# New engine orders for a convolution-attention kernel, with smaller pieces for one DMA and narrower filler matmuls

## The chip, the cores and the metric

The kernel runs on the 8 NeuronCores of one Trainium2 chip. Each core works on its own 4 of the 32 images and nothing is exchanged between cores. The metric is device time in microseconds (us) of the slowest core, median of several runs.

## The reference, cut to what matters

Two residual layers over images of 56 x 56 pixels with 96 channels. The first is an outlook attention: each pooled position of a 28 x 28 grid has nine softmax rows of nine weights for each of 12 heads, weighs the 3 x 3 patch of the projected image with them, and the results are folded back (added where patches overlap). The second is a depthwise 3 x 3 convolution whose weights are signs.

```python
def _L0_conv_ref(x, W_v, W_a, b_a, W_o, b_o):
    ...
    v = x @ W_v
    ...
    x_pool = x.reshape(b, h, STRIDE, w, STRIDE, c).mean(axis=(2, 4))
    a = x_pool @ W_a + b_a
    a = a.reshape(b, h * w, HEADS, KK, KK).transpose(0, 2, 1, 3, 4)
    a = jax.nn.softmax(a * scale, axis=-1)
    out = jnp.einsum('bnpqk,bnpkd->bnpqd', a, v_un)
    ...
    folded = folded.at[:, ii[:, :, None, None], jj[None, None, :, :], :].add(out)
    y = folded[:, PAD:PAD + hh, PAD:PAD + ww, :]
    return y @ W_o + b_o
...
x = x + _L0_conv_ref(_gn(x), L0_conv_W_v, L0_conv_W_a, L0_conv_b_a, L0_conv_W_o, L0_conv_b_o)
x = x + _L1_conv_ref(_gn(x), L1_conv_w)
```

`_gn` normalises each image by group means and variances.

## The kernel before, in words

**Images.** A core's four images are numbered 0 to 3, and the orders also know a number 4. Image 0 is shared out: its 12 heads ride along as extra partitions ("riders", four heads each) with images 1, 2 and 3, so the attention's heavy part runs three times on 128 partitions instead of four times on 96. Number 4 (`TAIL`) is image 0 again, when its second layer is done at the end.

**Halves.** Each image is worked in two halves (`h` 0 and 1) of 14 or 15 grid rows, in the order `HALVES`. A half needs: pooling (`pa`, `pb`), normalised pooled values (`pnorm`), nine logit matmuls (`log`) and their reads (`logr`), the softmax in three thirds (`max`, `sub`, `exp`, `sum`, `inv`, `up`, `mul`), and the split of the weights into two 16-bit parts: `high` writes part 0 into `parts[0]`, `low` writes the rest into `parts[1]`. DMAs on SP then move these parts to `stack[h]` (step `stack`, six DMAs each), where they are the matmul operand; for image 0 they go to HBM instead (step `stash`, three DMAs each), and later from there into the rider rows of a stack (step `xstack`, two DMAs: the first moves 12 rows of 27 pieces, which for half 0 are 23,490 bytes in one run). `parts` exists once: `high` of a half waits until part 0 of the half before has left it, `low` until part 1 has:

```python
after(eng, ("high", i, h, k // THIRDS), moved(*half_before(i, h), 1))
...
after(eng, *passes("mul", i, h, n), moved(*half_before(i, h), 0))
```

**Products.** For each of images 1, 2 and 3 there are 64 slots (32 for each half). A slot is: `bcast` (TensorE spreads stack rows over 128 partitions into PSUM), `product` (VectorE multiplies by the projected image, 128 x 784), and `add` (TensorE accumulates through the output weights). Where a step `pre` stands for the slot, GpSimd adds the product's two halves first and `add` needs one float32 matmul instead of two. Four classes of pixels follow each other in a half; after each ScalarE reads the sum out (`yout`), and TensorE starts the next class only then.

**Second layer.** For a strip of 8 rows, `ctr` or `pctr` and eight taps: on VectorE (`tap`), on GpSimd with ScalarE's help (`signed`, `ptap`), or on TensorE (`conv`, three rows of three taps, read by `join`). It needs the image's mean and variance (`ga1`, `sq1`, `gb1`, `norm1`) and the normalised copy (`rim`). `ow` is the projection of image 0's rider results (three float32 matmuls, two of them on 32 partitions), read by `oadd`. `out` and `store` write a strip.

**Orders.** Every engine runs a written list of steps (`SYNC`, `TENSOR`, `SCALAR`, `VECTOR`, `GPSIMD`) strictly in order, and each step waits by semaphores for what it needs. `kind:image.half.piece` names a step, and `-` a range. `either` and `shared` steps can stand in more than one engine's list. The side matmuls use two PSUM banks in turn, so each waits until the one two places before it was read. `warm` steps are matmuls without use that fill TensorE's waiting time.

Of the kernel before, what the change touches and what calls it, by code (L numbers as in the profile page):

```python
# [1327 lines left out]
```

## Time and profile before

| | |
|---|---|
| median of 3 runs | 510.51 us (508.51 to 511.71) |
| the profiled execution | 508.36 us |
| its span, slowest core (core 1) | 506.6 us |
| spans of the 8 cores | 501.5 to 506.6 us |
| busy: TensorE, VectorE, GpSimd, ScalarE | 471.8, 444.2, 369.3, 292.7 us |

The profile is one execution. PE is TensorE's matmul, PEld its weight load, DVE VectorE, ACT ScalarE, POOL GpSimd, SP the engine that issues the DMAs. A number such as L1203 is a line of the kernel. Times stand in us from the first instruction of the core.

### The profile page before, as it was taken

The page shows a single profiled execution, that of the slowest core. Times are in us where ns is not written, and L with a number is a line of the kernel's source. Part 1 is how long each engine was busy: PE and PEld are TensorE (multiplying, and loading weights), DVE is VectorE, ACT ScalarE, POOL GpSimd, SP SyncE. Part 2 cuts the span into 40 slices and gives each one's busy share as a digit, 9 for nine tenths or more (in the row PEclk, how much of TensorE's full clock was granted, in tenths as well). Part 3 has the DMA queues.
Part 4 walks back from the last instruction along what each step waited for, and adds up shares of the span by engine and source line. Part 5 has one row for each costly group of instructions (what it writes and reads, how often), then busy time and mean ns, then how long its engine had stood idle before and what let it go on. Part 6 is the DMA issues. An engine that isn't in the chain of part 4 may idle for free.

```text
span 506.6 us, 6134 instructions; the slowest of 8 cores (501.5 to 506.6 us)
## 1 busy us (share of the span) xinstructions
PE 471.8 (93%) x1882; PEld 262.8 (52%) x1882; DVE 444.2 (88%) x502; ACT 292.7 (58%) x445; POOL 369.3 (73%) x314
## 2 busy tenths in 40 slices
PE   4999888899999999999799997999999999999993
PEld 3856764455454555555455554555556554334552
DVE  4379989999999999999999996999999999845691
ACT  5889977727787747744471506132227532447784
POOL 5267987699879967998859987665659844244896
PEclk9999999999999999999999998999999999856997
DMA  8513375403855432042320460047200000000122
GB/s 194 139 37 108 81 184 132 120 0 56 99 67 117 69 95 56 0 42 25 86 53 1 96 126 24 14 51 147 34 16 14 16 28 27 1 15 6 49 83 68
DMA packets 23528, 32.60 MB, mean 64 GB/s; under 512 B 3336, under 2 KB 22080, under 8 KB 23424
## 3 DMA queue, kind: packets, MB, share of 16 engines
q1 hardware_dynamic: 23496, 32.21, 30.5%
q8 instruction: 15, 0.25, 0.2%
q14 instruction: 17, 0.14, 0.1%
HBM read 11.82 MB, written 9.49 MB: 42 GB/s over the span
## 4 chain that ended last, share of the span: by engine, by line
PE 58%; POOL 11%; DVE 10%; issue 9%; ACT 5%; SPq 3%; DMA 3%; POOLq 0%; DVEq 0%; ACTq 0%
PE acc L1203 24%; PE bc L1185 11%; POOL home L875 5%; DVE prod L1089 4%; PE side L1161 4%; PE side L1243 3%; PE acc L1201 3%; PE bc L1230 3%; POOL att L594 3%; DMA stack<-part 2%; PE side L1240 2%; POOL att L586 2%; PE side L1169 2%; PE bc L1161 1%; PE side L1134 1%
## 5 line engine op out<-in xcount | busy, mean ns | idle before, releaser
L1203 PE MATMUL acc<-prod,wo 128*128 128x392 f32 x522 | 195.1, 496 | 1.0 <-POOL prod L868 1.0
L1089 DVE TENSOR_TENSOR prod<-bc,VAL 128x784 f32<-128x784 f32 x192 | 180.8, 962 | 8.1 <-PE bc L1185 5.9
L868 POOL TENSOR_TENSOR prod<-prod 128x392 f32<-128x392 f32 x123 | 127.0, 1045 | 61.2 <-DVE prod L1089 60.8
L1203 PEld LDWEIGHTS acc<-prod,wo 128*128 128x128 f32 x522 | 96.4, 190 | 59.2 <-issue 11.2
L1185 PE MATMUL bc<-stack,sel 128*128 128x392 f16 x432 | 100.1, 338 | 6.3 <-DVE prod L1089 4.5
L1099 DVE SCALAR_TENSOR_TENSOR strip<-XP,taps,strip 96x448 f32<-96x448 f32 x105 | 71.4, 680 | 12.7 <-ACT strip L990 11.6
L1185 PEld LDWEIGHTS bc<-stack,sel 128*128 128x128 f16 x432 | 40.7, 99 | 71.8 <-issue 31.5
L603 POOL TENSOR_TENSOR part<-att,part 108x1260 f16<-108x1260 f32 (+3 forms) x24 | 60.0, 2512 | 7.1 <-DMA stack<-part 3.0
L875 POOL TENSOR_TENSOR home<-home,signed 96x448 f32<-96x448 f32 x40 | 45.3, 1135 | 16.4 <-ACT signed L1005 8.8
L625 ACT ACTIVATE part<-att 108x1260 f16<-108x1260 f32 (+1 forms) x18 | 43.0, 2406 | 22.5 <-DMA stack<-part 10.4
L616 ACT ACTIVATE att<-side,ba 108x392 f32<-108x392 f32 (+1 forms) x42 | 39.7, 985 | 26.8 <-PE side L1161 23.4
L586 POOL TENSOR_TENSOR att<-att,top 108x1260 f32<-108x1260 f32 (+3 forms) x29 | 54.4, 1896 | 0.5 <-DVE top L1064 0.3
L594 POOL TENSOR_TENSOR att<-att,top 108x1260 f32<-108x1260 f32 (+3 forms) x25 | 46.5, 1873 | 4.8 <-ACT top L968 4.6
L1161 PE MATMUL side<-pooled,wa 96*108 96x392 f32 (+1 forms) x108 | 44.0, 511 | 2.9 <-DVE VAL L627 1.1
L974 ACT ACTIVATE home<-acc,bo 128x392 f32<-128x392 f32 x24 | 14.8, 617 | 42.3 <-PE acc L1203 42.1
L963 ACT ACTIVATE att<-att 108x1260 f32<-108x1260 f32 (+1 forms) x24 | 29.3, 1220 | 10.9 <-POOL att L586 10.8
L1070 DVE TENSOR_REDUCE top<-att 108x140 f32<-108x1260 f32 (+1 forms) x24 | 33.5, 1400 | 1.4 <-ACT att L963 1.3
L1064 DVE TENSOR_REDUCE top<-att 108x140 f32<-108x1260 f32 (+1 forms) x24 | 33.0, 1407 | 0.8 <-ACT att L616 0.8
L1255 PEld LDWEIGHTS acc<-idn 96*96 96x96 f32 x260 | 29.1, 170 | 4.4 <-issue 4.4
L1255 PE MATMUL acc<-idn 96*96 96x112 f32 x260 | 31.1, 267 | 0.0
L1169 PE MATMUL side<-XN,wv 96*96 96x392 f32 (+1 forms) x64 | 27.0, 522 | 3.2 <-ACT VAL L625 0.9
L1134 PE MATMUL side<-idn,tok_in 112*96 112x112 f32 x140 | 22.4, 300 | 7.4 <-DMA tok_in<-in_x 6.0
(120 smaller groups left out, 611.8 us busy)
## 6 DMA issues: line engine op xcount, KB each, us to landing
...
```

What stands on the lines that cost most here:

```text
L586: ins.tensor_tensor(att[b][:, c, :], att[b][:, c, :], over_taps(top[b][:, c]), ALU.subtract).then_inc(done(engine, step), 1)
L594: ins.tensor_tensor(att[b][:, c, :], att[b][:, c, :], over_taps(top[b][:, c]), ALU.mult).then_inc(done(engine, step), 1)
L603: ins.tensor_tensor(low, a4(i, h)[:, :, r], high, ALU.subtract).then_inc(done(engine, step), 1)
L625: ins = nc.scalar.activation(to, source, ACT.Identity)
L868: nc.gpsimd.tensor_tensor(p[:, 0, :], p[:, 0, :], p[:, 1, :], ALU.add).then_inc(done("gpsimd", ("pre",)), 1)
L875: nc.gpsimd.tensor_tensor(y, y, signed[:, pool_taps.index((i, part, n)) % 2, :, :], ALU.add).then_inc(done("gpsimd", ("ptap",)), 1)
L1089: nc.vector.tensor_tensor(prod[:, slot_no(i, g) % PRODUCTS, :, :].rearrange("c a (i j) -> c a i j", j=WIN), b, v, ALU.mult).then_inc(done( ...
L1099: nc.vector.scalar_tensor_tensor(home(i)[:, rows_of_strip(part), :] if last else y, around(i, part, t), sg[:, t:t + 1], y, ALU.mult, ALU.a ...
L1161: nc.tensor.matmul(bank[0:QN, 0:ROWS[h] * WIN], wa[:, k, :, :], pooled[:, 0:ROWS[h], :], start=True, stop=True).then_inc(done("tensor", (" ...
L1185: last = nc.tensor.matmul(banks(i, g)[0:LANES, a, 0:UNIT], sel[:, which, :], stack[h][:, qi, ki * TAPS + kj, si:si + HALF, sj:sj + WIN], s ...
L1203: last = nc.tensor.matmul(acc[0:LANES, 0:UNIT], wo[:, :], prod[:, slot_no(i, g) % PRODUCTS, a, :], start=False, stop=s == LAST[c] and a == ...
L1255: nc.tensor.matmul(bank[0:CH, 0:moving.shape[-1]], idn[0:CH, 0:CH], moving, start=True, stop=True).then_inc(done("tensor", ("warm",)), 1)
```

## The change

Three edits. All five orders are written anew: the same steps, apart from 9 more fillers ahead of the first slot, 9 instead of 3 fillers after the last one, and 120 instead of 123 `pre` steps; some softmax steps, reads and copies change engine. The main DMA of `xstack` gets a limit on its last dimension, so that a row of half 0 goes as three pieces of 7,830 bytes. The fillers after the last slot are 112 columns wide instead of 196. The projections `ow` stay as they are. The lines of the orders that are spoken of here, and the code:

```diff
 SYNC = """
-load:0.6 load:0.1 load:0.5 load:0.3 load:0.2 load:0.4 load:0.0 setup:0.0 load:1.1 load:1.6 load:1.5 setup:0.1
...
-vstash:0.1 xstack:1.0.1 stack:1.0.0-1 xval:1.1 stash:0.1.0 load:4.3 stash:0.1.1 xstack:1.1.0-1 load:4.6 stack:1.1.0-1
-xval:2.0 xstack:2.0.1 xstack:2.0.0 stack:2.0.0-1 xstack:2.1.1 xstack:2.1.0 xval:2.1 stack:2.1.0-1 stack:3.0.1
-xstack:3.0.1 xstack:3.0.0 stack:3.0.0 store:1.0 xval:3.0 store:1.1-2 xstack:3.1.0 stack:3.1.0 xval:3.1 stack:3.1.1
...
+load:0.1-3 load:0.6 load:0.5 load:0.0 load:0.4 setup:0.1 load:1.1-2 load:1.5 setup:0.0 load:1.3 load:1.0 load:1.4
...
+xstack:1.0.0-1 stack:1.0.0-1 load:4.0 xval:1.1 load:4.3 load:4.2 stash:0.1.0-1 xstack:1.1.0-1 stack:1.1.0-1
+xstack:2.0.0-1 xval:2.0 stack:2.0.0-1 xstack:2.1.0-1 xval:2.1 stack:2.1.0-1 xstack:3.0.1 xstack:3.0.0 stack:3.0.1
+stack:3.0.0 xval:3.0 store:1.0-2 xstack:3.1.0-1 stack:3.1.0 xval:3.1 stack:3.1.1 store:1.3-6 store:2.0 store:2.2
...
 TENSOR = """
-in:0.6 in:0.1 in:0.5 in:0.2 in:0.0 in:0.3-4 in:1.1 ga0:0 warm:0.0-1 in:1.5-6 warm:0.2-15 gb0:0 warm:0.16-17 in:1.4
...
-bcast:3.58-59 add:3.56-57 bcast:3.60 out:2.4 add:3.58-59 bcast:3.61-62 addb:3.59 bcast:3.63 add:3.60-63 warm:3.0 ga1:3
-ow:4.5-6 warm:3.1 gb1:3 ow:4.3 out:2.6 warm:3.2 ow:4.4 conv:3.3.0 ga1:4 conv:3.3.1 out:3.4 conv:3.1.0 gb1:4 conv:3.1.1
...
+in:0.1-2 in:0.5 in:0.0 in:0.3 in:0.6 in:0.4 in:1.1 ga0:0 warm:0.0-1 in:1.5 in:1.2 warm:0.2-18 gb0:0 in:1.4 in:1.0
...
+bcast:3.60-61 add:3.57-59 bcast:3.62-63 addb:3.59 add:3.60 out:2.4 add:3.61-63 warm:3.0-3 ga1:3 ow:4.5-6 warm:3.4-6
+gb1:3 warm:3.7-8 ow:4.4 ow:4.3 out:2.6 conv:3.1.0 conv:3.3.0 ga1:4 conv:3.1.1-2 out:3.0 conv:3.3.1 gb1:4 conv:3.3.2
...
 SCALAR = """
...
-exp:0.1.0 logr:1.1.8 exp:0.1.2 exp:0.1.1 logr:1.1.2 up:0.1.0 high:0.1.0 up:0.1.1-2 high:0.1.2 high:0.1.1 logr:1.1.5
-pnorm:2.0 logr:1.1.7 inr:3.3 yout:1.0.0 logr:2.0.0 logr:2.0.8 exp:1.1.1 logr:2.0.5 exp:1.1.2 up:1.1.1 exp:1.1.0
-high:1.1.1 up:1.1.2 logr:2.0.7 up:1.1.0 logr:2.0.2 high:1.1.2 yout:1.0.1 logr:2.0.4 inr:3.6 high:1.1.0 ga0r:3 sq0:3.1
...
-up:3.1.2 Vr:3.0.1 yout:2.0.3 normed:3.1 up:3.1.1 ctr:1.1 outr:1.0 high:3.1.1 yout:2.1.0 ctr:1.2 outr:1.1 high:3.1.2
...
-sq1:3.1 sq1:3.0 oadd:4.5-6 gb1r:3 ctr:3.4 oadd:4.3 pctr:3.5 signed:3.2.0 pctr:3.2 signed:3.2.1 outr:2.6 oadd:4.4
-signed:3.2.2 ctr:3.0 signed:3.2.3-4 ga1r:4 sq1:4.1 signed:3.2.5 sq1:4.0 signed:3.2.6 outr:3.4 signed:3.2.7 ctr:3.6
...
+logr:1.1.5 high:0.1.1 inr:3.3 logr:1.1.7 pnorm:2.0 high:0.1.0 exp:1.1.1-2 up:1.1.1 inr:3.2 ga0r:3 sq0:3.1 up:0.1.2
+sq0:3.0 yout:1.0.0 exp:1.1.0 high:0.1.2 up:1.1.2 up:1.1.0 logr:2.0.0 logr:2.0.2-3 logr:2.0.7 high:1.1.0 yout:1.0.1
...
+exp:3.1.2 up:3.1.1 yout:2.0.3 up:3.1.0 Vr:3.0.2 normed:3.1 up:3.1.2 ctr:1.1 high:3.1.1 high:3.1.0 yout:2.1.0
...
+yout:3.1.2 ctr:2.5 outr:2.4 yout:3.1.3 ga1r:3 sq1:3.1 ctr:2.6 sq1:3.0 oadd:4.5-6 gb1r:3 ctr:3.4 oadd:4.4 ctr:3.0
+signed:3.2.0 pctr:3.2 pctr:3.5 signed:3.2.1 outr:2.6 signed:3.2.2 oadd:4.3 signed:3.2.3-5 ga1r:4 signed:3.2.6 sq1:4.1
...
 VECTOR = """
...
+product:1.5 max:1.1.2 product:1.6-7 sum:1.1.1 product:1.8 inv:1.1.1 product:1.9-10 sum:1.1.2 product:1.11-12 max:1.1.0
+inv:0.1.2 product:1.13-14 mul:0.1.6 product:1.15-16 sum:1.1.0 inv:1.1.2 inv:1.1.0 product:1.17 mul:1.1.0 product:1.18
+logr:2.0.8 product:1.19-22 high:1.1.1 product:1.23 high:1.1.2 product:1.24-25 low:1.1.6 product:1.26 logr:2.0.4
...
 GPSIMD = """
...
+mul:1.1.3 pre:1.9 low:0.1.3 sub:1.1.0 pre:1.14-15 low:0.1.6 mul:1.1.6 pre:1.18-22 low:1.1.3 low:1.1.0 pre:1.26 pb:2.1
...
-                sp.dma_start(to[:, :, 0:n], kept[:, :, 0:n]).then_inc(riders_stacked[h][p], DMAS)
+                sp.dma_start(to[:, :, 0:n], kept[:, :, 0:n],
+                             max_dma_last_dim=2 * KK * n).then_inc(riders_stacked[h][p], DMAS)
...
-                bank = free_bank(3) if i else acc
+                bank, moving = free_bank(3) if i else acc, idn[0:CH, 0:TP]
                 if i:

                     after(pe, ("product", i, BODY - 1))
-                    moving = wa[:, :, :, :].rearrange("c k q n -> c (k q n)")[:, 0:UNIT // 2]
```

## Rows read from the trace of the kernel before

**Rows 1.** Spans and mean granted clock of two cores.

```profile
core 1: 506.6 us, clock 0.963
...
core 4: 505.3 us, clock 0.970
```

**Rows 2.** Core 1 by stage, cut at each half's first product: busy us (instructions), clock, DMA.

```profile
99.90:165.80 65.90, 63.77 (x230) 33.67 (x229) 64.79 (x59) 44.04 (x56) 57.00 (x31) 1.00 0.46 70
165.80:224.30 58.50, 57.82 (x208) 31.18 (x207) 57.29 (x55) 37.98 (x40) 49.30 (x33) 1.00 0.24 46
224.30:284.60 60.30, 56.26 (x205) 30.32 (x204) 59.52 (x62) 27.70 (x38) 50.30 (x39) 1.00 0.25 42
284.60:335.50 50.90, 48.01 (x179) 25.99 (x178) 46.31 (x62) 16.48 (x23) 37.98 (x29) 0.97 0.29 61
...
379.70:432.90 53.20, 53.16 (x224) 29.53 (x222) 50.63 (x68) 25.01 (x42) 35.92 (x35) 1.00 0.07 20
432.90:506.60 73.70, 64.60 (x186) 29.76 (x186) 44.40 (x66) 46.59 (x88) 42.19 (x46) 0.77 0.13 38
```

**Rows 3.** Timeline: `stack:3.0.1`, `xstack`, `stack:3.0.0` issued; `high:3.1.1` on ACT; PE's next class.

```profile
282.47 0.78 SPq L732 DMA_DIRECT2D stack<-part  x1
...
288.54 1.82 SPq L762 DMA_DIRECT2D stack<-part_stash  x1
...
291.75 0.80 SPq L732 DMA_DIRECT2D stack<-part  x1
...
305.50 2.01 ACT L625 ACTIVATE part<-att 108x1008 f16<-108x1008 f32 x1 [10.36 <-DMA stack<-part]
...
308.14 0.99 PE L1201 MATMUL acc<-home,idn 96*128 96x392 f32 x2 [2.54 <-ACT home L974]
```

**Rows 4.** Groups of DVE by line: sum, inverse, high, logit read, tap; mean ns after the comma.

```profile
L1070 DVE TENSOR_REDUCE top<-att 108x140 f32<-108x1260 f32 (+1 forms) x24 | 33.5, 1400 | 1.4 <-ACT att L963 1.3
L1076 DVE RECIPROCAL top<-top 108x140 f32<-108x140 f32 (+1 forms) x24 | 23.4, 982 | 0.1
L627 DVE CAST part<-att 108x1260 f16<-108x1260 f32 x6 | 11.5, 1920 | 1.0 <-POOL att L594 0.8 <-DVE att L594 0.2
L618 DVE TENSOR_SCALAR att<-side,ba 108x392 f32<-108x392 f32 (+1 forms) x12 | 11.0, 927 | 0.4 <-PE side L1161 0.3
L1099 DVE SCALAR_TENSOR_TENSOR strip<-XP,taps,strip 96x448 f32<-96x448 f32 x105 | 71.4, 680 | 12.7 <-ACT strip L990 11.6
```

**Rows 5.** Chain of waits: eight matmul instructions of `add`, four float32 matmuls, in a row.

```profile
143.37 2.64 PE acc L1203 x8
```

**Rows 6.** Timeline: `stash:0.1.0` issued, `exp:1.1.0`, `product:1.22`, `low:1.1.3` on POOL, `low:1.1.0` on DVE.

```profile
120.13 2.67 SPq L746 DMA_DIRECT2D part_stash<-part  x3
...
131.14 1.25 ACT L963 ACTIVATE att<-att 108x1260 f32<-108x1260 f32 x1
...
140.01 0.98 DVE L1089 TENSOR_TENSOR prod<-bc,VAL 128x784 f32<-128x784 f32 x1
...
141.13 2.64 POOL L603 TENSOR_TENSOR part<-att,part 108x1008 f16<-108x1008 f32 x1 [1.36 <-DMA part_stash<-part]
...
148.46 3.94 DVE L603 TENSOR_TENSOR part<-att,part 108x1260 f16<-108x1260 f32 x1
```

**Rows 7.** The start: the fillers ahead of `gb0:0` (chain of waits), `normed:0.0`.

```profile
17.00 3.63 PE acc L1255 x28
...
22.48 1.15 DVE L620 TENSOR_SCALAR XN<-XP,stats 96x1680 f32<-96x1680 f32 x1 [5.86 <-POOL stats L847]
```

**Rows 8.** The end: core 1's clock, `ptap:3.2.5`, `conv` at both clocks.

```profile
442.00:446.00 4.00, 4.00 (x9) 1.53 (x7) 0.90 (x2) 0.98 (x4) 0.74 (x3) 0.50 0.01 4
...
464.93 1.13 POOL L875 TENSOR_TENSOR home<-home,signed 96x448 f32<-96x448 f32 x1 [4.05 <-ACT signed L1005]
...
457.34 4.69 PE L1230 MATMUL bc<-XP,diag 96*96 96x448 f32 x6
...
467.46 2.42 PE L1230 MATMUL bc<-XP,diag 96*96 96x448 f32 x6
```

More of the change, by code:

```diff
@@ L141 @@
+out:4.2 out:4.1 out:2.5 out:4.6 out:4.5
 """
 SCALAR = """
[L143 to L146 removed]
@@ L157 @@
-logr:3.0.4 high:2.1.1 exp:3.0.1 yout:1.1.2 exp:3.0.0 exp:3.0.2 up:3.0.1 yout:1.1.3 Vr:2.1.0 up:3.0.2 up:3.0.0 Vr:2.1.2
-ga1r:1 sq1:1.0 up:2.1.2 sq1:1.1 high:2.1.2 gb1r:1 rim:1.0 ctr:1.0 logr:3.1.0 yout:2.0.0 logr:3.1.7 high:3.0.1
-high:3.0.0 logr:3.1.1-2 normed:3.0 yout:2.0.1 exp:3.1.0 yout:2.0.2 exp:3.1.2 up:3.1.0 exp:3.1.1 Vr:3.0.0 Vr:3.0.2
-up:3.1.2 Vr:3.0.1 yout:2.0.3 normed:3.1 up:3.1.1 ctr:1.1 outr:1.0 high:3.1.1 yout:2.1.0 ctr:1.2 outr:1.1 high:3.1.2
-high:3.1.0 ctr:1.3 yout:2.1.1 outr:1.2 yout:2.1.2 ctr:1.4 Vr:3.1.0 yout:2.1.3 ga1r:2 sq1:2.1 sq1:2.0 ctr:1.5 gb1r:2
@@ new lines @@
+Vr:2.1.1 Vr:2.1.3 normed:3.0 Vr:2.1.2 ga1r:1 sq1:1.0-1 logr:3.1.4 logr:3.1.3 logr:3.1.7 logr:3.1.1 high:3.0.1
+logr:3.1.5 yout:2.0.0 gb1r:1 rim:1.1 ctr:1.0 logr:3.1.6 logr:3.1.2 yout:2.0.1 logr:3.1.8 exp:3.1.0-1 yout:2.0.2
+exp:3.1.2 up:3.1.1 yout:2.0.3 up:3.1.0 Vr:3.0.2 normed:3.1 up:3.1.2 ctr:1.1 high:3.1.1 high:3.1.0 yout:2.1.0
+high:3.1.2 outr:1.0 ctr:1.2 outr:1.1 yout:2.1.1 ctr:1.3 outr:1.2 yout:2.1.2 Vr:3.1.0 yout:2.1.3 Vr:3.1.3 ga1r:2
+sq1:2.1 sq1:2.0 Vr:3.1.2 gb1r:2 ctr:1.4 outr:1.3 yout:3.0.0 Vr:3.1.1 ctr:1.5 outr:1.4 yout:3.0.1 ctr:1.6 yout:3.0.2
@@ L211 @@
-tap:4.0.3 tap:4.4.2 tap:4.0.4 tap:4.4.3 tap:4.0.5 tap:4.4.4 tap:4.0.6 tap:4.4.5 tap:4.0.7 tap:4.4.6-7 tap:4.6.0-7
+pa:0.0 pb:0.0 normed:0.0 logr:0.0.0-1 logr:0.0.4 logr:0.0.6-7 pb:1.0 max:0.0.1 max:0.0.0 sub:0.0.5 Vr:0.0.2 sub:0.0.3
+Vr:0.0.3 max:0.0.2 sub:0.0.7 sum:0.0.1 Vr:0.0.1 inv:0.0.1 sum:0.0.0 sum:0.0.2 inv:0.0.0 inv:0.0.2 mul:0.0.1 high:0.0.1
+mul:0.0.7 mul:0.0.6 high:0.0.0 max:1.0.0 max:1.0.2 low:0.0.1 sub:1.0.6 Vr:1.0.0 sub:1.0.0 max:1.0.1 sub:1.0.2
+high:0.0.2 Vr:1.0.1 low:0.0.6 sum:1.0.2 low:0.0.8 inv:1.0.2 sum:1.0.0 Vr:0.1.2 inv:1.0.0 sum:1.0.1 mul:1.0.2 inv:1.0.1
@@ new lines @@
+normed:1.1 mul:1.0.3 high:1.0.0 logr:0.1.1 low:1.0.2 low:1.0.8 low:1.0.4-5 low:1.0.1 low:1.0.6 max:0.1.0-2 sub:0.1.0
+sum:0.1.1 logr:1.1.8 sum:0.1.0 inv:0.1.1 inv:0.1.0 product:1.0 sum:0.1.2 product:1.1-3 pb:2.0 product:1.4 max:1.1.1
+product:1.5 max:1.1.2 product:1.6-7 sum:1.1.1 product:1.8 inv:1.1.1 product:1.9-10 sum:1.1.2 product:1.11-12 max:1.1.0
+inv:0.1.2 product:1.13-14 mul:0.1.6 product:1.15-16 sum:1.1.0 inv:1.1.2 inv:1.1.0 product:1.17 mul:1.1.0 product:1.18
+logr:2.0.8 product:1.19-22 high:1.1.1 product:1.23 high:1.1.2 product:1.24-25 low:1.1.6 product:1.26 logr:2.0.4
@@ new lines @@
+max:3.0.2 product:1.61-62 sum:3.0.0 product:1.63 inv:3.0.0 product:2.0 sum:3.0.2 product:2.1 inv:3.0.2 sum:3.0.1
+product:2.2 inv:3.0.1 inv:2.1.2 mul:3.0.3 product:2.3-5 high:2.1.2 product:2.6-8 logr:3.1.0 product:2.9-12 high:3.0.2
+product:2.13-14 high:3.0.0 product:2.15 rim:1.0 product:2.16-17 tap:1.0.0 product:2.18-19 tap:1.0.1 product:2.20
+tap:1.0.2 product:2.21-22 tap:1.0.3 product:2.23 tap:1.0.4-5 max:3.1.0 product:2.24 max:3.1.1 product:2.25-26
+max:3.1.2 product:2.27-29 sum:3.1.1 product:2.30 inv:3.1.1 product:2.31-32 sum:3.1.0 product:2.33-34 inv:3.1.0
@@ new lines @@
+Vr:3.0.1 product:2.35 Vr:3.0.0 sum:3.1.2 product:2.36 inv:3.1.2 Vr:3.0.3 tap:1.0.6 product:2.37-39 tap:1.0.7
+product:2.40 tap:1.1.0 product:2.41 tap:1.1.1 product:2.42-43 tap:1.1.2 product:2.44 tap:1.1.3 product:2.45 tap:1.1.4
+product:2.46 tap:1.1.5 product:2.47 tap:1.1.6 product:2.48 tap:1.1.7 product:2.49 tap:1.2.0 product:2.50 tap:1.2.1
+product:2.51-52 tap:1.2.2 product:2.53 tap:1.2.3 product:2.54 tap:1.2.4 product:2.55 tap:1.2.5 product:2.56 tap:1.2.6
+product:2.57-58 tap:1.2.7 product:2.59-60 low:3.1.6 product:2.61 tap:1.3.0 product:2.62-63 tap:1.3.1 product:3.0
```

217 lines of the change are left out of this document (99 added, 118 removed).

## The prediction

> **What bounds the kernel now.** I read the spans of the cores first, since the metric is the slowest core. Core 1 ends last, 1.3 us behind core 4, and at the lower mean clock [rows 1]. All cores do the same work, so what sets core 1 apart is its clock, and I keep 1.3 us as a term of its own.
>
> Next I cut core 1's span at the first product of each half [rows 2]. In the first and third row VectorE is busy for all but about 1 us of the stage (64.79 of 65.90, 59.52 of 60.30). In the second, TensorE and VectorE are both within 1.3 us of the 58.50. In the last half TensorE has 53.16 of 53.20. So a microsecond taken from VectorE in image 1's first or image 2's first half is worth about one; a microsecond put on TensorE in image 1's second or image 3's second half costs about one. Two stretches have room: the fourth row, where TensorE has 48.01 and VectorE 46.31 of 50.90, and the tail, where VectorE has 44.4 and GpSimd 42.19 of 73.70.
>
> The timeline of the fourth row says why it has room [rows 3]: `high:3.1.1` stands ahead of `yout:2.1.0` on ScalarE and waits 10.36 us for the last piece of the first half's stack, which lands 305.50 − 282.47 = 23.0 us after the first issue. `yout` is late by that, TensorE waits 2.54 us, and VectorE starves behind it. That is the "late landing".
>
> **The body, stage by stage.** I count what each engine's list has between two halves' first products, before and after, and price the difference by the group means on VectorE: a sum 1.40, an inverse 0.98, a cast of `high` 1.92, a logit read 0.93, a tap 0.68 [rows 4]. A dropped `pre` costs TensorE one more float32 matmul: eight instructions, four float32 matmuls, took 2.64, so 0.66 each [rows 5]. Value copies and reads that pass between engines cancel over the body where I don't name them.
>
> Image 1, first half: VectorE loses a `low` (3.94 for the one shown [rows 6]), a logit read, a sum and an inverse, and gets two casts: −3.94 + 3.84 − 0.93 − 1.40 − 0.98 = −3.4; a pooling half and a value copy come in, about 1 together by the nearest rows: **−2.4**. Second half: two `pre` fewer, +1.32 on a TensorE with 0.7 to spare: **+0.6**. Image 2, first half: four logit reads, a sum, an inverse and a tap leave, two casts come: −3.72 + 3.84 − 1.40 − 0.98 − 0.68 = **−2.9**. Second half: five taps leave (−3.40), a sum, an inverse and a `low` come (2.38 and about 2.0, up to 3.94), so +1.0 on VectorE; against it stands the stall. SP now issues both `xstack` pairs of image 3 ahead of the whole stack; before, they stood between its parts and took the queue from 288.54 to 291.75 [rows 3], so the landing can come 3.2 earlier, about 20 us after the first issue. But ScalarE now makes two casts instead of one ahead of `yout:2.1.0`, 2.0 more. TensorE's wait goes from 2.54 to 1.3: **−0.6** in all, and what is late next is the second cast. Image 3: one and three `pre` fewer, **+0.7** and **+2.0**. Sum of the body: −2.6.
>
> The price of the cut pieces has no row. The `xstack` pairs took about 3 us of SP and lie off the path when they are issued first; I take 0, with −3.2 and +3.2 (the whole shift of the landing, gained again or lost) as its ends. The Trainium skill speaks against the cut: *DMA: Bandwidth & Descriptors*, section "Rules for kernel authors", advises to coalesce many small transfers into a large one. It also says there, in the section "Why a DMA increments its semaphore by 16 and not by 1", that the number of engines of a transfer is the largest up to 16 that divides its outermost dimension, so 12 rows would use 12 engines, cut or not. By that the cut spreads nothing, and the time would be rival P below; no row here shows the engines of one transfer.
>
> **The stash of image 0, a wait that is added.** Before, `stash:0.1.0` was issued at 120.13 and part 1 had landed at 141.13, when `low:1.1.3` on GpSimd could start, after 1.36 of waiting: 21.0 us for both parts [rows 6]. In the new order ScalarE does `high:0.1.2` only after two squarings, `yout:1.0.0` and `exp:1.1.0`; that exponential started at 131.14 before and may move up a little. So the stash is issued at about 130, its first part lands half of 21 later, 140.5, its second at 151. VectorE now carries `high:1.1.1` behind `product:1.22`. That product ended at 140.99; without the sum, the inverse and the logit read VectorE is there at 137.7, and waits 2.8 for the first part. Then come `product:1.23`, another cast and two products; `low:1.1.6` is reached at about 147, and would wait 3.7 for the second part. Behind these waits stand all products of class four, so TensorE waits too. Together 6.2 at most; 0 at least, if the exponential comes 6 earlier and the transfers, with less beside them (a load stood between the two stashes), take less. I take **+2.5**: the first wait is near certain, the second hangs on the transfer. `low:1.1.3` on GpSimd holds `pre:1.26` back too, which costs TensorE at most one 0.66.
>
> **The start.** Three more fillers stand ahead of `gb0:0`: 28 instructions, 14 fillers, took 3.63, so 0.26 each [rows 7]: **+0.7**. SP issues the weights later; VectorE waits 5.86 for the statistics ahead of `normed:0.0` [rows 7], which covers up to seven late issues of under 0.8 [rows 3]. Bounds 0 to +2, the latter if the group matrix is among the last to land.
>
> **The tail.** GpSimd's chain of `ptap` waits 4.05 for ScalarE's `signed:3.2.5`, which stood behind `ga1r:4` and `sq1:4.1` [rows 8]; now `signed:3.2.3-5` come first and that gap goes. But `ga1:4` on TensorE stands behind two row sets of `conv` instead of one, so what is late next is image 0's statistics: one set is 2.42 at full clock and 4.69 at half [rows 8], and with the reads between them about 3.2 and 6.3. I take half of the gap, **−2.0**, with −4.05 and +2.3 (6.3 − 4.05) as ends. Three more taps and two joins on VectorE hide in its 29 us of idleness [rows 2]; the fillers are nine of 112 columns instead of three of 196 and fill waiting time.
>
> **The clock.** In core 1 TensorE was at 0.50, its lower level of 1.2 GHz, between 442 and 446 us while busy for 4.00 of 4.00 us [rows 8]. The Trainium skill says of this (*TensorE: Matmul & The Clock Gate*, section "What's actually happening") that throttled is the default and activity releases it; here a busy engine stayed throttled for that while. I take it that the slowest core of the new kernel doesn't lose as much as core 1: **−1.3**, with 0 as the other end.
>
> **Sum.** The profiled execution was 508.36, 1.76 over its span, and 2.15 under the median of 510.51. 508.36 − 1.3 + 0.7 − 2.6 + 2.5 − 2.0 = 505.7; with 2.15 added, **508**.
>
> **The rivals.** What a measurement of this kernel can tell from no change is about 1%, so 505.4 and 515.6 are the marks.
>
> C, the stalls vanish wholly: no stash wait, no wait at `yout:2.1.0` (another −1.3), the tail wins 4.05: 508.36 − 1.3 + 0.7 − 2.6 − 1.3 − 4.05 + 2.15 = 502. For it: TensorE and VectorE both have room where it happens [rows 2]. Against: ScalarE's new order for the stash.
>
> E, the whole stash wait falls on VectorE, 6.2 instead of 2.5: 511.5. For it: VectorE is the bound of just that stage. Against: the 21.0 held a load between.
>
> P, the pieces and the order don't bring the landing forward, or the second cast is what counts: TensorE waits 4.5 (2.54 + 2.0) instead of 1.3 ahead of image 2's second class: 511. It decides once the landing stays at 23 us.
>
> S, the slower one: the clock falls right after the last product on the slowest core, as core 1's did. The two conv sets ahead of `ga1:4` then run at half clock, 6.3 instead of 3.2, GpSimd's chain waits for image 0's statistics instead of for `signed`, and the tail loses 2.3; the 1.3 is not won. 508.36 + 0.7 − 2.6 + 2.5 + 2.3 + 2.15 = 513.4. It decides when the fall comes before the first conv set. For it: [rows 8]. Against: more fillers keep TensorE busy there.
>
> **How the numbers follow.** Forecast 0.40, C 0.24, E 0.16, P 0.10, S 0.10. The range goes from C to a little above S, 502 to 515, where E and P with a late start (+2) or with each other end too; some 0.2 of the chance, at the outer sides of C and S, is left out. Faster by over 1%: C and a small part of the forecast, 0.27. Slower by over 1%: S or E with another of them, 0.11. Within 1%: 0.62.
>
> **What the profile would show.** The first stage near 63.5 and the third near 57.4; `high:3.1.1` waiting some 3 us less than 10.36, and TensorE about 1 us ahead of `yout:2.1.0`'s class; `high:1.1.1` on VectorE with a DMA as releaser for about 2.5 us; `ptap:3.2.5` with no 4 us gap; `normed:0.0` within 1 us of 22.48. The prediction is wrong if the stash holds VectorE for over 5 us, if the landing still takes 23 us, or if the tail, now 73.7, is not shorter.

## The result and the profile after

The new kernel took 504.31 us (502.82 to 504.79, four runs) against 510.41 for the kernel before: a ratio of 0.9878, interval 0.9841 to 0.9916. The forecast was 508 in a range of 502 to 515.
```profile
core 0: 499.7 us, clock 0.985
...
core 2: 503.0 us, clock 0.986
```

To see where the time went I cut all eight cores at the first product of each half and after the last `add`, and take the median over the cores, in us:

| stage | forecast | before | after | difference |
|---|---|---|---|---|
| start | +0.7 | 100.0 | 102.0 | +2.0 |
| image 1, first half (stash wait in it) | +0.1 | 65.8 | 70.6 | +4.8 |
| image 1, second half | +0.6 | 58.5 | 58.0 | -0.5 |
| image 2, first half | -2.9 | 62.0 | 58.0 | -4.0 |
| image 2, second half | -0.6 | 51.3 | 49.5 | -1.8 |
| image 3, first half | +0.7 | 44.2 | 45.2 | +1.0 |
| image 3, second half | +2.0 | 55.4 | 56.7 | +1.3 |
| tail | -2.0 | 66.2 | 61.0 | -5.2 |

The differences sum to -2.4 (the median span went from 504.2 to 501.3). The slowest span of these two executions fell by 3.6, from 506.6 to 503.0, and the rest of the 6.1 us lies between executions: the profiled one was 2.05 below the median of its kernel before, and 0.48 above it after. The time is that of the slowest core, and the tail took 64.9 to 71.5 us from core to core before, 61.0 or 61.1 on each after. The windows of core 2, answering to [rows 2] (columns: window, length, then PE, PEld, DVE, ACT, POOL busy, clock, DMA share, GB/s):

```profile
104.40:175.00 70.60, 65.60 (x230) 34.44 (x230) 64.00 (x60) 38.93 (x53) 59.53 (x32) 0.98 0.48 70
...
233.10:290.90 57.80, 56.11 (x204) 30.09 (x203) 51.64 (x55) 28.39 (x42) 50.12 (x38) 1.00 0.29 46
290.90:340.10 49.20, 48.22 (x184) 25.67 (x183) 48.68 (x61) 15.94 (x21) 39.43 (x31) 1.00 0.31 65
...
441.90:503.00 61.10, 51.82 (x195) 25.98 (x193) 44.93 (x68) 45.78 (x86) 39.81 (x44) 0.91 0.15 45
```

In the first row neither TensorE nor VectorE fills the stage: 5.0 and 6.6 us are idle. In the second, VectorE has room (51.64 of 57.80) and TensorE, at 56.11, has become the bound.

Two timelines of core 2 answer to [rows 6] and [rows 3]. First the stash: SP's issue, two casts of `high` on VectorE, a `bcast` on TensorE, `low:1.1.3` and `low:1.1.0` on GpSimd with `pre:1.26` behind, and TensorE's `add:1.26-27`.

```profile
134.22 6.67 SPq L747 DMA_DIRECT2D part_stash<-part  x6
...
144.55 2.33 DVE L628 CAST part<-att 108x1008 f16<-108x1008 f32 x1
...
147.68 1.44 DVE L628 CAST part<-att 108x1260 f16<-108x1260 f32 x1
...
147.82 0.52 PE L1187 MATMUL bc<-stack,sel 128*128 128x392 f16 x2 [1.44 <-DVE prod L1091]
...
151.81 7.94 POOL L604 TENSOR_TENSOR part<-att,part 108x1008 f16<-108x1008 f32 x2 [5.88 <-DMA part_stash<-part]
159.71 1.01 POOL L870 TENSOR_TENSOR prod<-prod 128x392 f32<-128x392 f32 x1
...
160.78 2.35 PE L1205 MATMUL acc<-prod,wo 128*128 128x392 f32 x4 [2.19 <-POOL prod L870]
```

VectorE's casts show no DMA as releaser: by 144.55 the first part had landed. The wait sits on GpSimd, 5.88 us for the second part, and TensorE gets it through `pre:1.26`: 2.08 to 2.71 us on five cores, 0.90 to 0.93 on cores 0, 1 and 4. The clock falls there, at 157 to 162 us, on all cores but core 0. A second wait of TensorE, 1.44 here and 1.42 to 1.44 on every core, is for the product that stands behind VectorE's first cast. Then the late landing: SP's first `xstack` and `stack:3.0.1` issues, the two casts on ScalarE, `yout:2.1.0`, and TensorE's next class.

```profile
288.05 0.30 SPq L763 DMA_DIRECT2D stack<-part_stash  x1
...
289.52 0.80 SPq L733 DMA_DIRECT2D stack<-part  x1
...
308.92 4.52 ACT L626 ACTIVATE part<-att 108x1008 f16<-108x1008 f32 x2 [2.84 <-DMA stack<-part]
313.34 0.61 ACT L976 ACTIVATE home<-acc,bo 128x392 f32<-128x392 f32 x1
...
314.07 0.97 PE L1203 MATMUL acc<-home,idn 96*128 96x392 f32 x2
```

The landing takes 308.92 - 289.52 = 19.4 us instead of 23.0 (19.0 to 20.5 over the cores, 22.8 to 24.0 before), ScalarE waits 2.84 instead of 10.36, and TensorE's class has no wait in its row. Before, it waited 2.34 to 3.52 us there, and the clock fell on all eight cores at 309 to 315 us; after, it falls on none. The start answers to [rows 7]; first the chain of waits, then VectorE's timeline:

```profile
17.70 6.35 PE acc L1255 x34
```

```profile
25.97 1.15 DVE L621 TENSOR_SCALAR XN<-XP,stats 96x1680 f32<-96x1680 f32 x1 [5.30 <-POOL stats L849]
```

Seventeen fillers took 6.35 us here, 0.37 each, not 0.26. Core 2 is the slowest in this: the other cores took 4.1 to 5.5 us, and the fourteen took 3.8 to 4.9 before. The granted clock was 1.00 in this stretch on every core, before and after. And the tail, answering to [rows 8]: a window with the clock, then GpSimd's timeline, `ptap:3.2.0` to `ptap:3.2.6` in one row and `ptap:3.2.7`.

```profile
442.00:446.00 4.00, 3.89 (x17) 1.73 (x16) 3.00 (x6) 3.42 (x8) 0.00 (x0) 1.00 0.00 0
```

```profile
454.70 8.80 POOL L877 TENSOR_TENSOR home<-home,signed 96x448 f32<-96x448 f32 x7 [3.41 <-ACT home L999]
464.37 1.13 POOL L877 TENSOR_TENSOR home<-home,signed 96x448 f32<-96x448 f32 x1 [0.86 <-ACT signed L1007]
```

The 4.05 before `ptap:3.2.5` is gone. The granted clock stays at its upper level, 2.4 GHz, through the tail until 490 us on every core. Before, it fell on all eight: on core 1 at 439, on the others at 449 to 455, and core 2 shows what TensorE did ahead of it:

```profile
446.00:450.00 4.00, 2.71 (x11) 1.19 (x11) 3.09 (x5) 2.83 (x6) 1.05 (x2) 1.00 0.01 4
450.00:458.00 8.00, 8.00 (x15) 2.99 (x14) 5.91 (x11) 4.52 (x10) 5.65 (x5) 0.57 0.07 22
```

It stood idle for 1.3 of 4 us, then worked the next 8 us at 0.57.

### The profile page after: what moved, and what is told of

It is laid out like the page before. It is cut to its first block, busy times and chain, and to the rows that moved or that the text cites. A ratio compares the mean times of both kernels' runs of the same rounds, so it can differ in the third digit from the quotient of the medians.

```text
span 503.0 us, 6199 instructions; the slowest of 8 cores (499.7 to 503.0 us)
## 1 busy us (share of the span) xinstructions
PE 469.4 (93%) x1918; PEld 265.2 (53%) x1918; DVE 444.5 (88%) x501; ACT 289.3 (58%) x445; POOL 368.1 (73%) x312
## 4 chain that ended last, share of the span: by engine, by line
PE 53%; POOL 15%; DVE 10%; issue 7%; ACT 7%; DMA 5%; SPq 2%; POOLq 0%; DVEq 0%; ACTq 0%
PE acc L1205 24%; PE bc L1187 10%; POOL home L877 7%; PE side L1163 4%; PE acc L1203 3%; PE side L1171 3%; DVE prod L1091 3%; POOL part L604 3%; DMA part_stash<-part 2%; PE side L1136 2%; POOL prod L870 2%; ACT att L617 2%; DVE top L1066 2%; PE acc L1255 2%; POOL att L595 2%
## 5 line engine op out<-in xcount | busy, mean ns | idle before, releaser
L1205 PE MATMUL acc<-prod,wo 128*128 128x392 f32 x528 | 197.1, 496 | 3.6 <-POOL prod L870 3.6
L870 POOL TENSOR_TENSOR prod<-prod 128x392 f32<-128x392 f32 x120 | 124.9, 1053 | 57.5 <-DVE prod L1091 57.3
L1187 PE MATMUL bc<-stack,sel 128*128 128x392 f16 x432 | 99.7, 336 | 4.0 <-DVE prod L1091 3.4
L604 POOL TENSOR_TENSOR part<-att,part 108x1260 f16<-108x1260 f32 (+3 forms) x24 | 61.6, 2582 | 9.4 <-DMA part_stash<-part 5.9
L617 ACT ACTIVATE att<-side,ba 108x392 f32<-108x392 f32 (+1 forms) x47 | 44.2, 982 | 31.7 <-PE side L1163 29.7
L1163 PE MATMUL side<-pooled,wa 96*108 96x392 f32 (+1 forms) x108 | 45.9, 521 | 2.0 <-ACT att L617 0.7
L626 ACT ACTIVATE part<-att 108x1260 f16<-108x1260 f32 (+1 forms) x15 | 36.2, 2421 | 5.9 <-DMA stack<-part 2.8
L1255 PEld LDWEIGHTS acc<-idn 96*96 96x96 f32 x278 | 33.5, 182 | 4.5 <-issue 4.5
L1255 PE MATMUL acc<-idn 96*96 96x112 f32 x278 | 35.5, 281 | 0.0
L1136 PE MATMUL side<-idn,tok_in 112*96 112x112 f32 x140 | 24.2, 316 | 7.7 <-DMA tok_in<-in_x 6.7
```

The source lines that it names most:

```text
L604: ins.tensor_tensor(low, a4(i, h)[:, :, r], high, ALU.subtract).then_inc(done(engine, step), 1)
L617: ins = nc.scalar.activation(to, source, ACT.Identity, scale=1.0 if scale is None else scale, bias=bias)
L870: nc.gpsimd.tensor_tensor(p[:, 0, :], p[:, 0, :], p[:, 1, :], ALU.add).then_inc(done("gpsimd", ("pre",)), 1)
L1163: nc.tensor.matmul(bank[0:QN, 0:ROWS[h] * WIN], wa[:, k, :, :], pooled[:, 0:ROWS[h], :], start=True, stop=True).then_inc(done("tensor", (" ...
L1187: last = nc.tensor.matmul(banks(i, g)[0:LANES, a, 0:UNIT], sel[:, which, :], stack[h][:, qi, ki * TAPS + kj, si:si + HALF, sj:sj + WIN], s ...
L1205: last = nc.tensor.matmul(acc[0:LANES, 0:UNIT], wo[:, :], prod[:, slot_no(i, g) % PRODUCTS, a, :], start=False, stop=s == LAST[c] and a == ...
```

## The experiments

All are the new kernel with the edit shown, but for the one that starts from the kernel before. Ratios are against the kernel before (the new one's is 0.9878).

**The rider rows in one piece.**

```diff
-                sp.dma_start(to[:, :, 0:n], kept[:, :, 0:n],
-                             max_dma_last_dim=2 * KK * n).then_inc(...)
+                sp.dma_start(to[:, :, 0:n], kept[:, :, 0:n]).then_inc(...)
```

> The new kernel without the limit on the last dimension, so the 23,490-byte rider rows go in one run again. My theory (the order of the issues moved the landing, the cut is worth nothing): the time stays within 1 us of the new kernel's 504.3, and image 2's second half stays at 49.2 to 50.3 us with the first stack landing some 19.4 us after its first issue, as in the new kernel. Rival (the cut is what brought the landing forward): the landing comes at 22 us or later, TensorE waits about 3 us ahead of image 2's second class, and the time is near 507.

504.03 us, ratio 0.9891 (0.9861 to 0.9921); the stack lands 18.9 to 20.4 us after its first issue, and image 2's second half takes 49.6. The cut is worth nothing that can be measured, either way. The advice of the Trainium skill that the prediction weighed (*DMA: Bandwidth & Descriptors*, "Rules for kernel authors") is to coalesce many small transfers into one large; the cut changes the pieces inside one transfer, so no run here tests that advice.

**SP's old place for the rider rows.** This edit ran twice, the first time alone:

```diff
-... xstack:3.0.1 xstack:3.0.0 stack:3.0.1 stack:3.0.0
+... stack:3.0.1 xstack:3.0.1 xstack:3.0.0 stack:3.0.0
```

> The new kernel with SP's old place for image 3's rider rows: both xstack pairs between the first and the second part of the first half's stack. Theory (the issues in between cost the landing about 3 us): the stack lands 22 to 23 us after its first issue instead of 19.4, high:3.1.1 waits 5 to 6 us instead of 2.8, TensorE waits 2 to 3 us ahead of image 2's second class, and image 2's second half takes 51.5 to 52.5 us instead of 49.5; time 506 to 507. Rival (SP starts the stack earlier by what the xstacks no longer take ahead of it, so the landing of the whole is the same): the stage stays within 0.5 us of 49.5.

Its four runs took 507.76, 529.59, 563.38 and 793.81 us, and in the profiled one, the last of these, the clock was near 0.56 on every core, so nothing could be compared. The same edit went into the last run, with a second one far away in the tail:

```diff
 TENSOR
-gb1:3 warm:3.7-8 ow:4.4 ow:4.3 out:2.6 conv:3.1.0
+gb1:3 warm:3.7-8 ow:4.3 out:2.6 ow:4.4 conv:3.1.0
 SCALAR
-ctr:3.4 oadd:4.4 ctr:3.0 signed:3.2.0 pctr:3.2 pctr:3.5 signed:3.2.1 outr:2.6 signed:3.2.2 oadd:4.3
+ctr:3.4 signed:3.2.0 pctr:3.2 oadd:4.3 pctr:3.5 signed:3.2.1 outr:2.6 oadd:4.4 ctr:3.0 signed:3.2.2
```

> The new kernel with two edits in stages far apart, each read in its own stage. First, both xstack pairs of image 3 stand again between the two parts of the first half's stack. Theory (the issues between cost the landing 3 us): high:3.1.1 waits 5 to 6 us instead of 2.8 and image 2's second half takes 51.5 to 52.5 us instead of 49.5; rival: within 0.5 us of 49.5. Second, the sequence ow:4.3, out:2.6, ow:4.4 with the read of ow:4.3 behind signed:3.2.0 and pctr:3.2, so TensorE waits about 1.5 us for it, as in the kernel before. Theory (that wait lets the clock fall near 450 us): the clock falls between 450 and 460 us on most cores, a conv row set behind it takes 4.7 us, and the tail takes 64 to 66 us; rival (the wait alone costs its length): no fall before 485 us, tail 62 to 63.

514.76 us, ratio 1.0074 (1.0050 to 1.0098): slower than the kernel before. The landing, on core 4 (SP's first issue, ScalarE's casts, TensorE's class):

```profile
287.06 0.78 SPq L732 DMA_DIRECT2D stack<-part  x1
...
310.21 4.46 ACT L625 ACTIVATE part<-att 108x1008 f16<-108x1008 f32 x2 [5.12 <-DMA stack<-part]
...
315.29 0.97 PE L1202 MATMUL acc<-home,idn 96*128 96x392 f32 x2 [2.07 <-ACT home L975]
```

23.2 us again (23.0 to 24.0 over the cores), 5.12 of waiting, and TensorE's 2.07 back. The stage takes 53.0 against 49.5: on six cores the clock falls behind that wait, at 312 to 317 us, and the two without that fall took 51.4 and 51.6. So the order of SP's issues, not the size of the pieces, moved the landing. The wait in the tail, on core 2 (timeline of `ow:4.4` and of two rows of `conv:3.1.0`, then the windows around):

```profile
453.55 1.81 PE L1241 MATMUL side<-home,unride 128*96 128x448 f32 x2 [2.29 <-ACT home L983]
...
458.51 1.81 PE L1228 MATMUL bc<-home,idn 96*96 96x448 f32 x2
460.12 3.46 PE L1231 MATMUL bc<-XP,diag 96*96 96x448 f32 x6
```

```profile
448.00:452.00 4.00, 3.26 (x13) 1.30 (x11) 3.80 (x6) 1.23 (x3) 1.48 (x6) 0.99 0.00 0
452.00:462.00 10.00, 8.45 (x11) 2.87 (x12) 2.54 (x5) 5.72 (x13) 3.48 (x4) 0.50 0.06 17
```

The clock falls on all eight cores at 452 to 457, and the tail takes 67.8 against 61.0: a wait of 2.29 us, with the fall, costs 6.8. That is more than the 64 to 66 that I expected for a wait of 1.5; the `conv` row took 3.46 and not 4.7, as the clock rose within it.

**The same sequence without the late read.** An earlier try had the same order on TensorE and read `ow:4.3` at once, ahead of `signed:3.2.0`:

```diff
 SCALAR
-ctr:3.4 oadd:4.4 ctr:3.0 signed:3.2.0 ... outr:2.6 signed:3.2.2 oadd:4.3
+ctr:3.4 oadd:4.3 signed:3.2.0 ... outr:2.6 oadd:4.4 ctr:3.0 signed:3.2.2
```

> The new kernel with the projections ow of image 0 in the old sequence: ow:4.3, out:2.6, ow:4.4, read in that sequence, so ow:4.4 waits for the read of ow:4.3 again. All nine fillers stay. Theory (this wait of TensorE, some 1.3 us, is what lets the clock fall near 450 us on all cores of the kernel before): the fall is back on most cores between 450 and 462 us and the tail takes 62.5 to 65 us. Rival (the fall comes from something else in the old tail, as the place of the conv row sets): no fall before 485 us, tail 61 to 62.

506.13 us, ratio 0.9917 (0.9880 to 0.9953), tail 61.6, no fall before 491 us. Taken alone that looks like the rival, but the row of `ow:4.4` on core 2 shows that the wait it was to bring was 0.22 long:

```profile
451.37 0.99 PE L1241 MATMUL side<-home,unride 128*96 128x448 f32 x2 [0.22 <-ACT home L983]
```

So it stands beside the run above as the same sequence without the wait; in the tail the two differ only in the place of that read. The run above has a tail longer by 6.2. Of this the wait is 2.1, and some 4.2 stand in the four groups of matmuls behind it, which took 1.81, 3.30, 1.81 and 3.46 us there and 0.99, 1.74, 0.99 and 2.42 here: an estimate from these rows.

**The old fillers, and the new ones alone.**

```diff
 TENSOR (new kernel; 196 columns each)
-warm:3.0-3 ga1:3 ow:4.5-6 warm:3.4-6 gb1:3 warm:3.7-8 ow:4.4
+warm:3.0 ga1:3 ow:4.5-6 warm:3.1 gb1:3 warm:3.2 ow:4.4
```

> The new kernel with the three fillers of 196 columns after the last slot, in the old places, instead of nine of 112. Theory (the fillers keep TensorE's clock at its upper level through the statistics of image 3): without them the clock falls at about 450 us on all cores, as in the kernel before, the conv row sets take 4.7 instead of 2.4 us, and the tail grows from 61.0 to 64 to 66 us, the time from 504.3 to about 508. Rival (the order of signed strips and conv row sets did it): no core's clock falls before 485 us or the fall costs nothing, the tail stays within 1 us of 61.0.

Ratio 0.9875 (0.9795 to 0.9956), from two of four runs; the median of all four is 508.10. In the profile seven cores have a tail of 60.7 to 60.8 and no fall before 490 us, so the theory is wrong for them. Core 0 fell at 444 and needed 72.1; in the two runs of four that the comparison leaves out, one and two cores took 509 to 513 us.

```diff
 TENSOR (kernel before; 112 columns each)
-warm:3.0 ga1:3 ow:4.5-6 warm:3.1 gb1:3 ow:4.3 out:2.6 warm:3.2 ow:4.4
+warm:3.0-3 ga1:3 ow:4.5-6 warm:3.4-6 gb1:3 ow:4.3 out:2.6 warm:3.7-8 ow:4.4
```

> The kernel before with nine fillers of 112 columns after the last slot, in the new places, instead of three of 196; nothing else changed. Theory (the fillers prevent the early fall that only some cores have, the new order prevents the fall near 450 us that all have): no core falls before 448 us, the tail is 64 to 65 us on every core, and the slowest core is 506 to 508 us instead of 510. Rival (the fillers hold the clock throughout): no fall before 480 us, tail near 62, time 505 to 506. Third (they do nothing): tails of 65 to 71.5 us as before, time 510.

508.23 us, ratio 0.9972 (0.9945 to 0.9998). No core falls before 448, all fall between 448 and 452, behind this wait (core 2), and the tail takes 65.2, but 67.3 to 68.9 on three cores, where 64 to 65 was expected on all:

```profile
448.31 0.99 PE L1240 MATMUL side<-home,unride 128*96 128x448 f32 x2 [1.47 <-ACT home L982]
```

Whether the fillers end the early fall, more runs can tell. Core 1, which had it, stands at a mean clock of 0.963, the other cores of that execution at 0.970 and more. In the 25 runs of the kernel before that this ratio rests on, 36 of 200 cores stand at 0.965 or less; in the eight with the nine fillers, none of 64. With the old fillers in the new order it was 3 of 32 cores. Fillers of another number and of another width came together, so which of the two counts is not shown.

**ScalarE's old order in the tail.**

```diff
 SCALAR
-signed:3.2.3-5 ga1r:4 signed:3.2.6 sq1:4.1 signed:3.2.7 sq1:4.0
+signed:3.2.3-4 ga1r:4 sq1:4.1 signed:3.2.5 sq1:4.0 signed:3.2.6-7
```

> The new kernel with ScalarE's old order in the tail: signed:3.2.5 behind ga1r:4 and sq1:4.1 again, signed:3.2.6 behind sq1:4.0. Theory (the new place of the signed strips is worth some 2 to 3 us of the tail): ptap:3.2.5 waits 2.5 to 3 us again, the tail takes 63 to 64 us instead of 61.0, and the time is 506 to 507.5. Rival (the clock is the whole gain, GpSimd's chain takes it up elsewhere): the tail stays within 0.7 us of 61.0.

507.41 us, ratio 0.9948 (0.9919 to 0.9977), tail 63.7 (63.0 to 66.1). GpSimd's gap ahead of `ptap:3.2.5` is back, and TensorE waits further on, for ScalarE's normalised copy of image 0 (core 0):

```profile
464.07 1.13 POOL L877 TENSOR_TENSOR home<-home,signed 96x448 f32<-96x448 f32 x1 [3.02 <-ACT signed L1007]
...
474.05 0.99 PE L1229 MATMUL bc<-home,idn 96*96 96x448 f32 x2 [2.20 <-ACT att L706]
```

That wait is 2.2 us on all eight cores, and the clock falls on all of them there, at 470 to 475 us. So what the old order costs is not GpSimd's gap alone.

**Without pre:1.26.**

```diff
 GPSIMD
-low:1.1.3 low:1.1.0 pre:1.26 pb:2.1
+low:1.1.3 low:1.1.0 pb:2.1
```

> The new kernel without pre:1.26 on GpSimd (its add takes one float32 matmul more, 0.66 us). Theory (the stash's late second part holds low:1.1.3 on GpSimd, and only pre:1.26 behind it hands that on to TensorE and VectorE): the waits of 2.2 us before add:1.26 and 2.7 us before product:1.30 go, the fall of the clock at about 158 us goes with them on most cores, and image 1's first half takes 67 to 68.5 us instead of 70.6; time 501.5 to 503. Rival (the stage is held by VectorE's own longer steps): it stays at 70 us or more, with 0.7 us added on TensorE.

Image 1's first half takes 68.4, and no core's clock falls near 158 us, where seven did. By the other runs it is the fall that this saves: in the seven kernels that leave this stage as it is in the new kernel, 13 cores have no fall in it and took 66.6 to 68.8 us (median 68.2) with `pre:1.26` in place, the other 43 took 67.8 to 72.5 (median 70.9). On core 2 `low:1.1.3` waits as before, and the adds have no wait in their row:

```profile
149.08 7.86 POOL L604 TENSOR_TENSOR part<-att,part 108x1008 f16<-108x1008 f32 x2 [5.83 <-DMA part_stash<-part]
...
156.88 2.13 PE L1205 MATMUL acc<-prod,wo 128*128 128x392 f32 x6
```

Yet the time is 504.52, ratio 0.9891 (0.9846 to 0.9937), and not the 501.5 to 503 that I expected. Over the runs the median core gains 1.1 us (499.5 against 500.6), the slowest only 0.5 (502.1 against 502.6).

**The stash earlier, twice.** First the last third's inverse, multiplication, `high` and `low`:

```diff
 VECTOR
-product:1.1-3 pb:2.0 ... product:1.6-7 ... max:1.1.0 inv:0.1.2 product:1.13-14 mul:0.1.6 product:1.15-16
+product:1.1-2 inv:0.1.2 product:1.3 pb:2.0 ... product:1.6 mul:0.1.6 product:1.7 ... max:1.1.0 product:1.13-16
 SCALAR
-inr:3.3 logr:1.1.7 ... up:1.1.1 inr:3.2 ga0r:3 sq0:3.1 up:0.1.2 sq0:3.0 yout:1.0.0 exp:1.1.0 high:0.1.2
+inr:3.3 up:0.1.2 logr:1.1.7 ... up:1.1.1 high:0.1.2 inr:3.2 ga0r:3 sq0:3.1 sq0:3.0 yout:1.0.0 exp:1.1.0
 GPSIMD
-sub:1.1.0 pre:1.14-15 low:0.1.6 mul:1.1.6
+sub:1.1.0 low:0.1.6 pre:1.14-15 mul:1.1.6
```

> The new kernel with the last third of image 0's second half earlier: its inverse, multiplication and high cast, and the last low on GpSimd, so the stash is issued some 10 us (first part) and 5 us (second part) earlier. Theory (image 1's first half is long, 70.6 us, because low:1.1.3 on GpSimd waits 5.9 us for the stash's second part and holds pre:1.26 and so add:1.26 and the products behind it): that wait is gone, the stage takes 66.5 to 67.5 us, and the time is 500 to 501. Rival (the stage is bound by the work of VectorE and TensorE, both 66 us busy, and the wait is cover): the stage stays within 1 us of 70.6 and the time within 1 us of 504.3.

And once by less, with `low:0.1.6` in its place:

```diff
 VECTOR
-product:1.9-10 sum:1.1.2 product:1.11-12 max:1.1.0 inv:0.1.2 product:1.13-14 mul:0.1.6 product:1.15-16
+product:1.9 inv:0.1.2 product:1.10 sum:1.1.2 product:1.11 mul:0.1.6 product:1.12 max:1.1.0 product:1.13-16
 SCALAR
-inr:3.2 ga0r:3 sq0:3.1 up:0.1.2 sq0:3.0 yout:1.0.0 exp:1.1.0 high:0.1.2
+inr:3.2 up:0.1.2 ga0r:3 sq0:3.1 high:0.1.2 yout:1.0.0 exp:1.1.0 sq0:3.0
```

> The new kernel with only the first part of the last third earlier, and by less: inverse and multiplication 3 to 5 products earlier, high:0.1.2 between the two squarings, low:0.1.6 where it was. Theory: the stash's first part goes out 3 to 5 us earlier, its second no longer queues behind it, low:1.1.3 waits 1 to 3 us instead of 5 to 6, and image 1's first half takes 67.5 to 69.5 us instead of 70.6; time 502 to 503.5. Rival (as with the larger move, each place that gives the stash time takes it from a product or an output): the stage stays at 70 us or more.

506.39 us (ratio 0.9935, 0.9905 to 0.9965) and 507.96 (0.9977, 0.9957 to 0.9998). Both times the theory failed: the stage takes 71.9 and 73.9, longer than 70.6. The rival of the first run missed as well, as stage and time grew by more than 1 us; that of the second held. The first part of the stash went out 7 us earlier (124.8 against 131.8 on core 4) and 5 us earlier (129.1 against 134.2 on core 2), the second part at the same 135.1 and 2.5 us later. The first kernel, on core 4, has no DMA wait ahead of `low:1.1.3` any more:

```profile
144.91 4.89 POOL L870 TENSOR_TENSOR prod<-prod 128x392 f32<-128x392 f32 x4 [0.85 <-DVE prod L1091]
149.77 6.74 POOL L604 TENSOR_TENSOR part<-att,part 108x1008 f16<-108x1008 f32 x2
```

but VectorE waits five times between 128 and 140, 5.6 us together. In the second kernel, on core 2, the multiplication of `mul:0.1.6` takes 3.71 and holds `product:1.12`, and TensorE waits 4.37 for that (VectorE's row, then TensorE's):

```profile
122.81 3.71 DVE L595 TENSOR_TENSOR att<-att,top 108x1260 f32<-108x1260 f32 x1 [0.38 <-ACT top L970]
...
127.47 0.83 PE L1187 MATMUL bc<-stack,sel 128*128 128x392 f16 x2 [4.37 <-DVE prod L1091]
```

**Fewer fillers at the start, and both gains together.**

```diff
 TENSOR
-ga0:0 warm:0.0-1 in:1.5 in:1.2 warm:0.2-18 gb0:0
+ga0:0 warm:0.0-1 in:1.5 in:1.2 warm:0.2-9 gb0:0
```

> The new kernel with 8 instead of 17 fillers ahead of gb0:0. Theory (the fillers run at the lower clock and hold gb0:0 back beyond its squares, which are done 3 us before it): gb0:0 starts at about 21 instead of 24 us, the first product comes 2 us earlier, at 100, and the time is near 502. Rival (without the fillers the clock rises later and the logits and projections behind them take that back): the first product stays within 0.7 us of 102 or comes later.

504.44 us, ratio 0.9881 (0.9844 to 0.9917). `normed:0.0` starts 1.4 us earlier in the median (22.8 against 24.2), the first product 0.4 (101.6 against 102.0, with cores from 99.7 to 104.1): the rival. The theory's premise was wrong too, as the fillers of the new kernel ran at a granted clock of 1.00.

> The new kernel without pre:1.26 and with 8 fillers ahead of gb0:0. If the two gains per core hold side by side (2.2 us in image 1's first half, about 0.5 us at the start), most cores take 497 to 499 us, and the time, which is that of the slowest, 501 to 503. If what the slowest core loses to the clock elsewhere decides, the time stays at 503.5 to 504.5 whatever the median core gains.

504.76 us, ratio 0.9869 (0.9834 to 0.9904). The median core takes 498.3 over the runs and the slowest 502.8, so the second case, 0.3 above its range: no version here is shown to beat the new kernel.

## Why the prediction was right or wrong

**The direction and the range held, the size did not.** 508 was forecast, 1% being no change; the measured gain is 6.1 us, 1.2%, with the lower end of its interval at 0.8%. What happened is a mix: a price near E's in image 1, though not on VectorE, and C's gains at the landing and in the tail, there more than C's. It was luck that the stages came out within 1.0 of the forecast: errors of +4.7 in image 1's first half and -3.2 in the tail cancel, with smaller ones.

**The clock of the slowest core, -1.3, was too small for what stands behind it.** I took the fall of the clock as core 1's misfortune. A fall was in every core's tail; core 1 had it earlier and longer. The median core's tail lost 5.2 and core 1's 10.5 (71.5 to 61.0), so the slowest span of the profiled execution fell by 3.6, from 506.6 to 503.0, while the median core's fell by 2.9. Over more runs the slowest core stood 3.6 to 4.6 above the median one before, and 1.5 after, so the term measured 2.1 to 3.1.

**The tail, -2.0, measured -5.2.** The gap before `ptap:3.2.5` went as said, and the old order of `signed` costs 2.7 (63.7 against 61.0), where I took half of 4.05; but in that 2.7 is a wait of TensorE with a fall of the clock, and the gap's own part is not shown. What I left out is the wait ahead of `ow:4.4`, 1.3 us on seven cores, and the fall that follows it: with a longer wait put back the fall is back on all eight cores, with the sequence but without the wait it is not. These prices don't add up to the 5.2. The nine fillers alone leave that fall and take about 1 us off the median tail (66.2 to 65.2). The earlier fall, that of core 1 at 439, is gone with them, as far as the mean clocks of the runs tell. Rival S did not come: no clock fell ahead of the conv row sets.

**Image 1's first half, +0.1, measured +4.8, was wrong in two steps.** "VectorE waits 2.8 for the first part" did not happen. VectorE was there 40.2 us into the stage (144.55 - 104.39), not 37.8 (137.7 - 99.9): its steps saved 0.9 up to that place and not 3.3. Over the whole stage I had it save 2.4, and the steps, each from start to end, sum to 68.1 after and 68.0 before (medians of the cores): on core 2 the two `low` took 6.0 together before and the one left takes 2.4, but the casts came in and a multiplication grew. The 63.5 that I named for this stage also left out the +2.5 of my own sum, by which it was 66.0. And "`low:1.1.3` holds `pre:1.26` back, which costs TensorE at most one 0.66" was the other error: 0.66 is the price of doing without that `pre`, not of waiting for it. Waiting cost 0.9 to 2.7 on TensorE, and the clock fell behind it on seven cores. Without that `pre` the stage is 2.2 shorter, as short as on the cores without a fall. Of the 2.6 us that remain above the old 65.8, TensorE's wait behind VectorE's first cast, 1.42 to 1.44 on every core, can be the larger part, as no wait there was over 0.8 before; no run takes it away, so this is argued and not shown, and the rest stays open. Moving the stash earlier only shifted waits to other places.

**Image 2.** The first half gained 4.0 against 2.9, by another reason than counted. The same `rim` took 3.90 before and 1.10 after, the same multiplication 3.05 and 1.40, so VectorE was relieved by about 8 us (59.5 to 51.6 on the cores shown); TensorE then became the bound, and the stage took 58.0. Part of the gain is again the clock: the two cores without a fall near 252 us took 60.3 before, the others 62.0 or more, and after none falls there. The second half gained 1.8 against 0.6: the landing moved by 3.6 where 3.2 was reckoned, ScalarE's two casts are done before TensorE comes to the class, and TensorE's wait went from 2.54 to nothing instead of 1.3. With the wait went the fall of the clock at 309 to 315, which the sum had not; in the run that brings the landing back it makes 1.3 to 2.5 us (51.4 and 51.6 without it, 52.9 to 53.9 with it). The sum also lacks two `pre` more in this half, 25 instead of 23, which by its own 0.66 take 1.3 off TensorE. Rival P's sign, a landing of 23 us, did not come, and the runs on it show the order at work and not the pieces.

**The start and image 3.** The start is +2.0 against +0.7. That is the bound that I named, but not shown to come by what I named for it. `normed:0.0` is 1.2 later in the median (24.2 against 23.0), so 0.8 arise behind it. Fewer fillers bring back 1.4 at `normed:0.0` but only 0.4 at the first product, so something behind it, which I didn't find, decides. One candidate is the clock: it falls at 73 to 76 us on five cores of the new kernel, and before on core 4 alone, at 79, which was last at its first product (102.5). But with fewer fillers the three cores without such a fall start at 99.7 to 101.2, in the new kernel at 101.4 to 104.4, so it can't be the whole. Image 3 came as reckoned from missing `pre` steps, +1.0 and +1.3 against +0.7 and +2.0; image 1's second half gave -0.5 against +0.6, for a reason that no run shows.
